# Deformable tokenizer: first image's coordinates spread by TensorE, hats and sampling in three parts, six stem banks, one image a coordinate transfer

## The edit

Seven things are changed together. `stem_cp` gets memory of its own. The stem uses a ring of six PSUM banks, and all twelve pieces are issued before the first offsets. The first image's coordinates take no transfer: VectorE masks them by tap (`masked`), TensorE multiplies by a 0/1 matrix (`pick`), which leaves x and y on 120 partitions in PSUM, and ScalarE reads the distances from there. The other images' coordinates come in one transfer each. The hats and products of images 0 to 2 are made in three parts; for image 0 VectorE makes the fifth product too and TensorE samples part by part. The transposes of an image's pixels are issued three images ahead, interleaved with the sampling, and ScalarE takes all of them out of PSUM (before, VectorE took four images). Sampling alternates between two pairs of banks; ScalarE's second part of y distances (tiles 3 and 4) of image n+2 is placed behind the first sampled half of image n.

```diff
-        stem_cp = [sampled[:].rearrange("c t n -> c (t n)")[:, g * GPIX:(g + 1) * GPIX] for g in range(GRPS)]
+        stem_cp = [m.sb(f"stem_cp{g}", [CH1, GPIX]) for g in range(GRPS)]
-        ps_cp = [m.ps(f"ps_cp{u}", [CH1, BANK]) for u in range(2)]
+        ring = m.ps("ring", [P, CP_RING * BANK])                      # CP_RING = 6
+        ps_pt = banks[2:4]
+        ps_smp = [[banks[4][0:CH1], banks[5][0:CH1]], [banks[0][0:CH1], banks[1][0:CH1]]]
+        def parts(n):
+            if n == 0:
+                return [(0, 1), (1, 3), (3, KT)]
+            return [(0, 2), (2, KT - 1), (KT - 1, KT)] if n < 3 else [(0, KT)]
 # transfers
+            load(pick[:], A["pick"], pix_in)
-                for k, (a, b) in enumerate(((first, first + 1), (first + 1, first + GRP))):
-                    sp.dma_start(coords_b[:, a:b]..., offD[a:b]....partition_broadcast(PT)).then_inc(coords_in[2 * g + k], 16)
+                for n in range(max(1, first), first + GRP):
+                    sp.dma_start(coords_b[:, n]..., offD[n:n + 1]....partition_broadcast(PT)).then_inc(coords_in[n - 1], 16)
 # TensorE
+            def pick_coords():
+                pe.wait_ge(masked_done, 1)
+                pe.wait_ge(cp_copied, GRPS * CP_PIECES)
+                for bank, cols in ((4, slice(PT, 2 * PT)), (0, slice(0, PT))):
+                    for h in range(2):
+                        last = pe.matmul(banks[bank + h][0:PT, 0:HALF_SMP], pick[:, cols], masked[...], start=True, stop=True)
+                    last.then_inc(picked, 1)
             stem_channels(0, range(CP_PIECES))
-            stem_channels(1, range(2))
+            stem_channels(1, range(CP_PIECES))
             offsets(0)
-            stem_channels(1, range(2, 4))
             offset_sums(0)
-            stem_channels(1, range(4, CP_PIECES))
+            stem_pixels(0)
+            pick_coords()
             offsets(1)
-            for n in range(IMGS):
-                stem_pixels(n)
+            sample_first(0)
+            stem_pixels(1)
             offset_sums(1)
-            warm_up(pe, ps_dcn, ident, 4)
+            sample_first(1)
+            stem_pixels(2)
+            sample_first(2)
+            stem_pixels(3)
-            for n in range(IMGS):
+            for n in range(1, IMGS):
                 sample(n)
+                if n + 3 < IMGS:
+                    stem_pixels(n + 3)
 # ScalarE, main loop
             for n in range(IMGS):
                 if n + AHEAD < IMGS:
-                    distances(n + AHEAD)
-                samples(n)
+                    distance_x(n + AHEAD)
+                    distance_y(n + AHEAD, 0, 3)
+                samples(n, 0)
+                if n + AHEAD < IMGS:
+                    distance_y(n + AHEAD, 3, KT)
+                samples(n, 1)
+                if n + 3 < IMGS:
+                    stem_pixels(n + 3)
 # GpSimd
-            for n in range(IMGS):
-                pool.wait_ge(haty_done, n + 1)
+            for n in range(1, IMGS):
+                pool.wait_ge(haty_done, parts_before(n + 1))
 # VectorE, one part of an image's hats
+            def hat_part(n, i):
+                a, b = parts(n)[i]
+                dve.wait_ge(absy_done, parts_before(n) + i + 1)
+                dve.tensor_scalar(y[:, a:b, :], y[:, a:b, :], 1.0, 1.0, ALU.min, ALU.subtract).then_inc(haty_done, 1)
+                if i < len(products(n)):
+                    a, b = products(n)[i]
+                    dve.tensor_tensor(w, w, coords_b[:, n, 1, :]...to_broadcast([PT, b - a, SMP]), ALU.mult).then_inc(wts_done, 1)
```

More of the change, by code:

```diff
@@ L67 @@
 HAT_RING = 4
+CP_RING = 6
 AHEAD = 2
@@ L263, in tokenizer @@
         stem_pt = m.sb("stem_pt", [PT, IMGS, KT, CH1])
-        ps_cp = [m.ps(f"ps_cp{u}", [CH1, BANK]) for u in range(2)]
+        ring = m.ps("ring", [P, CP_RING * BANK])
+        banks = [ring[:, b * BANK:(b + 1) * BANK] for b in range(CP_RING)]
         ps_off = m.ps("ps_off", [P, BANK])
-        ps_pt = [m.ps(f"ps_pt{u}", [PT, BANK]) for u in range(2)]
-        ps_smp = [m.ps(f"ps_smp{u}", [CH1, BANK]) for u in range(2)]
+        ps_pt = banks[2:4]
+        ps_smp = [[banks[4][0:CH1], banks[5][0:CH1]], [banks[0][0:CH1], banks[1][0:CH1]]]
+        picked_x, picked_y = (ring[0:PT, b * BANK:(b + 2) * BANK].rearrange("p (h s) -> p h s", s=BANK)[:, :, 0:HALF_SMP]
+                              for b in (4, 0))
         ps_dcn = m.ps("ps_dcn", [TP, BANK])
@@ L274, in tokenizer @@
             "cp_mm cp_copied cp_done off_mm off_copied off_summed off_done off_stored")
[L275 to L279, removed]
+        coords_in = [m.sem(f"coords_in{n}") for n in range(1, IMGS)]
+        pt_done, pt_mm, absx_done, hatx_done, absy_done, haty_done, wts_done, wts_last = m.sems(
+            "pt_done pt_mm absx_done hatx_done absy_done haty_done wts_done wts_last")
         smp_mm, smp_copied, dcn_mm, tokens_copied, tokens_done, ident_set = m.sems(
@@ L283, in tokenizer, with products, parts_before, products_before @@
         GCOLS = GRP // 2 * PIX
-        def arrival(n):
-            return 2 * (n // GRP) + (n % GRP > 0)
+        def parts(n):
+            if n == 0:
+                return [(0, 1), (1, 3), (3, KT)]
+            return [(0, 2), (2, KT - 1), (KT - 1, KT)] if n < 3 else [(0, KT)]
+        def products(n):
+            if n == 0:
+                return parts(0)
+            return parts(n)[:2] if n < 3 else [(0, KT - 1)]
+        def parts_before(n):
+            return sum(len(parts(i)) for i in range(n))
+        def products_before(n):
+            return sum(len(products(i)) for i in range(n))
         @run_on(nc.sync)
@@ L366, in stem_pixels @@
                 last.then_inc(pt_mm, 1)
+            def pick_coords():
+                pe.wait_ge(pix_in, 16 * 2)
+                pe.wait_ge(masked_done, 1)
+                pe.wait_ge(cp_copied, GRPS * CP_PIECES)
+                for bank, cols in ((4, slice(PT, 2 * PT)), (0, slice(0, PT))):
+                    for h in range(2):
+                        last = pe.matmul(banks[bank + h][0:PT, 0:HALF_SMP], pick[:, cols],
+                                         masked[:, h * TAPS // 2:(h + 1) * TAPS // 2, :].rearrange("c t q -> c (t q)"),
+                                         start=True, stop=True)
+                    last.then_inc(picked, 1)
@@ new lines, in sample_tile, with sample_first @@
+            def sample_tile(n, k, h):
+                rows = PT if k < KT - 1 else PT_LAST
+                return pe.matmul(ps_smp[n % 2][h][:, 0:HALF_SMP], stem_pt[0:rows, n, k, :],
+                                 wts[n % HAT_RING][0:rows, k, h * HALF_SMP:(h + 1) * HALF_SMP],
+                                 start=k == 0, stop=k == KT - 1)
+            def sample_first(part):
+                if part == 0:
+                    pe.wait_ge(pt_done, 1)
+                    pe.wait_ge(absx_done, 1)
+                pe.wait_ge(wts_done, part + 1)
+                for k in range(*parts(0)[part]):
+                    for h in range(2):
+                        last = sample_tile(0, k, h)
+                        if k == KT - 1:
+                            last.then_inc(smp_mm, 1)
@@ L368, in sample @@
             def sample(n):
-                pe.wait_ge(pt_done[n // GRP], n % GRP + 1)
-                pe.wait_ge(wts_done, n + 1)
-                pe.wait_ge(wts_last, n + 1)
+                pe.wait_ge(pt_done, n + 1)
+                starts = {a: i for i, (a, b) in enumerate(products(n))}
                 for h in range(2):
-                    if n > 0:
-                        pe.wait_ge(smp_copied, 2 * n + h - 1)
+                    if n >= 2:
+                        pe.wait_ge(smp_copied, 2 * (n - 2) + h + 1)
@@ L376, in sample @@
                     for k in range(KT):
[L377 to L380, removed]
+                        if h == 0 and k in starts:
+                            pe.wait_ge(wts_done, products_before(n) + starts[k] + 1)
@@ L381, in sample @@
+                        if h == 0 and k == KT - 1:
+                            pe.wait_ge(wts_last, n)
+                        last = sample_tile(n, k, h)
                     last.then_inc(smp_mm, 1)
@@ new lines, in distance_x @@
+            def distance_x(n):
+                if n == 0:
+                    act.wait_ge(pix_in, 16 * 2)
+                    act.wait_ge(picked, 1)
+                else:
+                    act.wait_ge(coords_in[n - 1], 16)
+                x = coords_b[:, n, 1, :]
+                src = picked_x if n == 0 else x
+                act.activation(x.rearrange("p (h s) -> p h s", h=2) if n == 0 else x, src, ACT.Abs, bias=pix_xy[:, 0:1]
+                               ).then_inc(absx_done, 1)
@@ L447, in distances, with distance_y @@
                 if n >= HAT_RING:
                     act.wait_ge(smp_mm, 2 * (n - HAT_RING + 1))
-                for k in range(KT):
-                    last = act.activation(wts[n % HAT_RING][:, k, :], coords_b[:, n, 0, :], ACT.Abs,
```

(77 more changed lines are left out.)

63 lines of the change are left out of this document (33 added, 30 removed).

## The program it belongs to

```python
def _L0_tok_ref(x, ...):
    h = conv2d(x, stem_w, stem_b, 4)            # 96x96 pixels -> 24x24, 96 channels
    h = leaky_relu(batchnorm(h, ...))
    offset = conv2d(h, off_w, off_b, 4)         # 2 x 16 taps for each of 6x6 positions
    h = deform_conv(h, offset, dcn_w, dcn_b)    # bilinear samples of h at (tap + offset), then 16 taps x 96 -> 192
    h = leaky_relu(batchnorm(h, ...))
    return h.reshape(B, C, Ho * Wo).transpose(0, 2, 1)
```

## Where the time went without the edit

| what | us |
|---|---|
| median of 3 executions (372.81 to 376.33) | 373.8 |
| the profiled execution, its own time | 376.15 |
| its span on the slowest core, core 4 (all cores 366.8 to 374.8) | 374.8 |
| TensorE busy (80% of the span) | 301.5 |
| VectorE busy (64%) | 238.8 |
| ScalarE busy (42%) | 158.3 |
| POOL busy (37%) | 138.4 |
| tokenizer: from the start to its last VectorE instruction | 98.5 |

### One profiled run, no edit

How to read it: one execution, slowest core, us unless ns; L and a number is a source line. 1 busy time by engine, 2 the same in 40 slices (tenths; PEclk the granted TensorE clock), 3 DMA queues, 4 the chain that set the end, 5 groups by cost and what they waited for, 6 DMA issues and landing times. The chain is left out here.

```text
span 374.8 us, 4350 instructions; the slowest of 8 cores (366.8 to 374.8 us)
## 1 busy us (share of the span) xinstructions
PE 301.5 (80%) x1520; PEld 208.8 (56%) x1520; DVE 238.8 (64%) x390; ACT 158.3 (42%) x313; POOL 138.4 (37%) x83
## 2 busy tenths in 40 slices
PE   7866889999788049859485666789879889999997
PEld 6344558777664027425232323667668758877666
DVE  1557999941353079496699997459460489538662
ACT  2537968420045335852554551252315133334310
POOL 0004476540030199594399992052020082000000
PEclk9886899999998559975989999999899999999999
DMA  7674681000199588129386300000000000000000
GB/s 151 152 142 100 165 193 38 26 26 0 50 266 206 107 208 170 32 42 166 52 104 115 80 0 0 2 0 2 1 2 1 2 0 2 2 0 1 2 0 24
DMA packets 16280, 24.66 MB, mean 66 GB/s; under 512 B 4470, under 2 KB 14425, under 8 KB 15827
## 3 DMA queue, kind: packets, MB, share of 16 engines
q1 hardware_dynamic: 16259, 24.38, 31.2%
HBM read 24.04 MB, written 0.33 MB: 65 GB/s over the span
## 5 line engine op out<-in xcount | busy, mean ns | idle before, releaser
L988 POOL TENSOR_TENSOR mb_bu<-mb_du,mb_b_row 128x864 f32<-128x864 f32 x32 | 63.6, 2019 | 32.3 <-DMA mb_b_row<-bc_scratch 21.5
L836 PE MATMUL mb_ps_y<-mb_prod,ident 128*128 128x512 f32 (+1 forms) x88 | 41.8, 606 | 40.3 <-DVE mb_prod L1042 40.3
L935 ACT ACTIVATE mb_hs<-mb_delta,mb_a_neg 128x288 f32<-128x288 f32 x96 | 43.0, 491 | 39.5 <-DVE mb_prod L1042 32.9
L836 PEld LDWEIGHTS mb_ps_y<-mb_prod,ident 128*128 128x128 f32 x88 | 17.2, 212 | 63.4 <-DVE mb_prod L1042 49.8
L493 POOL TENSOR_TENSOR tok_wts<-tok_wts,tok_coords_b 96x576 f32<-96x576 f32 x8 | 30.2, 3772 | 49.7 <-DVE tok_wts L557 49.7
L1034 DVE TENSOR_TENSOR_SCAN mb_hs<-mb_hs,mb_bu 128x864 f32<-128x864 f32 x22 | 42.9, 1948 | 8.8 <-POOL mb_bu L988 8.7
L378 PE MATMUL tok_ps_smp<-tok_wts,tok_stem_pt 120*96 120x288 f32 (+1 forms) x160 | 42.4, 423 | 3.4 <-POOL tok_wts L493 2.1
L378 PEld LDWEIGHTS tok_ps_smp<-tok_wts,tok_stem_pt 120*96 120x96 f32 (+1 forms) x160 | 26.8, 170 | 18.2 <-issue 7.3
L450 ACT ACTIVATE tok_wts<-tok_coords_b,tok_pix_xy 120x576 f32<-120x576 f32 x40 | 27.4, 762 | 0.0
L1042 DVE TENSOR_TENSOR mb_prod<-mb_hs,mb_c_row 128x864 f32<-128x864 f32 x22 | 23.3, 1057 | 2.7 <-DMA mb_c_row<-bc_scratch 1.9
L1686 PE MATMUL exp_ps<-exp_feat,w_exp_w 96*128 96x288 f32 x96 | 24.7, 411 | 0.2 <-DVE exp_hh L1837 0.2
(11 more groups left out here) (329 smaller groups left out, 552.4 us busy)
## 6 DMA issues: line engine op xcount, KB each, us to landing
mb_b_row<-bc_scratch SPq DMA_DIRECT2D x32, 144.0 KB, 5.1
mb_c_row<-bc_scratch SPq DMA_DIRECT2D x32, 144.0 KB, 4.9
tok_coords_b<-offset_scratch SPq DMA_DIRECT2D x2, 1620.0 KB, 14.3
w_exp_w<-in_e_w SPq DMA_DIRECT2D x1, 2304.0 KB
tok_w_dcn<-in_dcn_w SPq DMA_DIRECT2D x1, 1152.0 KB, 9.6
w_mlp_w<-in_ffn_w SPq DMA_DIRECT2D x2, 576.0 KB
tok_coords_b<-offset_scratch SPq DMA_DIRECT2D x2, 540.0 KB, 6.6
tok_patches<-in_patches SPq DMA_DIRECT2D x6, 168.0 KB, 4.8
```

The costliest lines, as they stand in the source:

```text
L836: last = pe.matmul(ps_y[:, at_cols], ident[:], flat(x)[:, at_cols], start=n == 0, stop=n == UNITS - 1)
L935: last = act.activation(hs[n % HS_RING][:, k * TOK:(k + 1) * TOK], delta[d][:, k, :], ACT.Exp, scale=a_neg[:, k, s:s + 1])
L988: pool.tensor_tensor(bu[n % RING][:], du[d][:], b_row[n % ROW_RING][:].unsqueeze(1).to_broadcast([P, DT, TOK]), ALU.mult).then_inc(bu_done, 1)
```

## Timing with the edit

Run time went down by 2.8%.

The changed kernel takes 363.86 us, the median of 4 executions (362.81 to 365.48). The kernel before, run beside it, gave 373.8 us. The ratio is 0.9724 with a 95% interval of 0.9651 to 0.9798, that is 10.3 us of 373.8; the two medians differ by 9.9 us. The forecast of 368.5 us had the direction and half the size, and its range (365 to 372) does not hold the time.

The account below looks back on a forecast made before the run. It took TensorE to bound the tokenizer's second half. An earlier start of 9.4 us, less 2.5 for the parts, plus 0.9 won back, less 2.5 for transposes, gave 373.8 - 5.3 = 368.5 us, range 365.0 to 372.0.

Parts of the forecast that it names:

- The stretch that sets the end: Tokenizer's second half, 56 to 98 us: TensorE busy 40.5 of 42 us, so its beginning sets the end.
- The start of the hats: Ahead of TensorE's bound stretch: image 1's coordinates land near 25.4 us, some 9.4 us before their use at 34.84.
- the parts "give back about 2.5 us": Hats and products to image 2: POOL starts behind VectorE's products, losing about 2.5 us; image 2 ready near 43.2.
- won back by sampling in parts: Start of TensorE's bound stretch: sampling in parts recovers some of the wait, about 0.9 us.
- The transposes: In the bound stretch TensorE also transposes two images, 2 x 1.26 = 2.5 us more.
- The way to the other side: Coordinate transfers of images 1 to 3 land together near 34 us; stretch starts as before, about 376.5 us; slower 0.05.

## Looking back

### Why the forecast had the direction but half the size

The main cause of the outcome is that the hats start earlier. Image 1's distances begin at 26.44 us instead of 34.19 (means of the eight cores), and this 7.75 us reaches the end undiminished; with 2.3 us that the making of images 1 and 2 in parts gains, less 0.3 for all else, the tokenizer ends 9.75 us earlier. The kernel takes 363.9 instead of 373.8 us (ratio 0.9724, 0.9651 to 0.9798). The changed kernel and three variants of it that keep the parts, with image 1 starting anywhere from 26.44 to 33.98 us, all took 62.6 to 63.0 us from there to the end of the stage.

**The stretch that sets the end.** The forecast said that TensorE bounds the second half of the tokenizer and that the gain is how much earlier this stretch begins. That held: 42 us of it hold 40.8 us of TensorE work at a granted clock of 1.00 (40.5 before), it begins 10.57 us earlier on the one core compared of each kernel, and the stage ends 9.92 us earlier there.

**The start of the hats, 9.4 us forecast, 7.75 us measured.** The size was near, the mechanism only half right, so the nearness is partly luck. The forecast let the landing of image 1's transfer set the start. In the changed kernel ScalarE finds these coordinates there; it comes late because its program first evicts the transposes of image 2, which TensorE issues behind the second of the three parts of image 0's sampling. So image 0's chain sets the start. With image 0's coordinates put back on a transfer, image 1 started 7.5 us later without waiting for its own, and the kernel took 369.3 us. With the stem back in two banks it started 5.0 us later (367.6 us, a part of it slower clock in the stem), with one transfer for images 1 to 3 it started 2.8 us later (365.0 us) and did wait for the transfer. The three sum to 15.3 us, twice the gain: they are chains that end near one another, and the latest counts, so none has a share of its own.

**The step that failed: the parts "give back about 2.5 us".** The forecast reckoned that POOL, placed behind VectorE's products, would finish image 2 later, 2.5 us more than the 15.4 us from image 1's landing before, and that its end sets TensorE's start but for about 0.9 us won back by sampling in parts: 1.6 us lost in all. The runs show the other sign. From image 1's distances to the end of image 2's POOL product the changed kernel takes 14.4 us on every core, 1.0 less than before: VectorE begins image 1's hats 2.1 us behind its distances instead of 4.1, as the first part needs two tiles only, and POOL's product takes 1.55 us where it took 3.77 beside VectorE's. And POOL's end no longer decides when TensorE starts, for the changed code waits for POOL's product at the fifth tile alone: on one core image 2's sampling starts at 39.34 us, its POOL product at 39.83. With images 1 and 2 made whole the stretch from image 1's distances to the end of the stage is 65.1 us, with the parts 62.8, so they gain 2.3 us.

What pays is that TensorE and VectorE both begin on the first tiles. With whole images TensorE stands idle for 6.4 us and, on a core on which image 1's distances start at 26.9 us in both kernels, begins image 1 at 35.46 instead of 31.39 us. It then samples it in 7.0 to 7.3 us, at a granted clock of 0.64 to 0.79 from 36 to 44 us. With POOL kept quick and only the sampling held back until the whole image was ready, the 2.3 us were lost (65.35). With whole images and 27 idle products in the gap the clock stayed at 1.00, sampling took 5.07 us, and 1.1 of the 2.3 us came back; there VectorE set the pace, which ended image 3's product 19.87 us behind image 1's distances against 18.55 with parts. (The kernels took 369.4 us with whole images, 368.3 with the sampling held back and 365.6 with the idle products, the changed kernel 363.9; their starts differ by up to 1.6 us, which the stretch leaves out.) The parts do not spare TensorE the slow clock: in the changed kernel image 1's sampling takes 6.8 to 8.4 us, at a granted clock of 0.50 to 0.75 from 32 to 36 us, but it begins 4 us sooner. On three cores this still costs some 0.4 us; the others wait for VectorE anyway.

**The transposes, 2.5 us forecast, about 0.6 us measured.** A row with a count of 10 was taken for one image; it is two images of five transposes. In the changed kernel one image's five take 0.57 us, and the next sampling starts 0.41 us behind their start. The bound stretch as a whole, with the transposes of two images in it, grew by 0.65 us.

**All else behind the start.** The kernel with images 1 and 2 whole took 65.1 us from image 1 to the stage's end, the kernel before 64.8: transposes between the samplings, the second pair of sampling banks and all else behind the start but the parts come to 0.3 us together. That small sum hides terms of both signs. With the gap filled the kernel with whole images took 64.0 us, 0.8 less than before, where TensorE had waited for POOL's product, which ended 1.26 us behind VectorE's; the slow clock behind the unfilled gap adds 1.1. The second pair of banks, the split y distances and image 0's own parts were not tried by themselves.

**The sum.** Forecast: 9.4 for the start, less 1.6 for the parts (2.5 less 0.9), less 2.5 for the transposes, 5.3 us. Measured on the stage: 7.75 + 2.3 - 0.3 = 9.75 us. The sign of the parts is a swing of 3.9 us, the transposes and all else one of 2.2; the start took 1.65 us of it back.

**The way to the other side** was that the three transfers land together near 34 us. It did not come about: even one transfer for all three had image 1 started at 29.24 us on the mean. (The forecast's sum for that case, 373.8 + 2.5, is 376.3 us and not 376.5.)

### What to carry to other kernels

Where one engine bounds the second half of a stage, follow its first work back through every engine's program order: a start that waits for nothing in the trace may be held by an instruction ahead of it on its own engine. Do not reckon a pipeline as if the consumer starts when the last producer is done, if the change lets it start with the first part: look in the code for the place at which each wait stands. Price a gap in TensorE's work with the clock behind the gap, not with the gap alone. Check what a count in a row stands for (matmul records, one image or two) before it is multiplied.

### What the runs showed of the hardware

A POOL product of 96x576 takes 1.55 us when no VectorE product runs beside it and 3.77 us when it starts 0.05 us behind a VectorE product of 2.56 us (both with two inputs from SBUF); it then ends 1.26 us behind VectorE's end (2.56 - 0.05 + 1.26 = 3.77), as if it had done most of its work after waiting for VectorE. The VectorE product is not slowed: products of one and two tiles take 0.76 and 1.36 us with POOL idle, 0.60 us more a tile, by which four tiles take 2.56. The reverse is seen as well: a VectorE hat of 120x576 takes 0.46 us alone and 1.66 us when POOL is at work, ending 0.3 us after POOL. The Trainium skill, "SBUF — State Buffer", section "Who interferes with whom", says that a VectorE instruction with two SBUF inputs contends with a GpSimd instruction that reads SBUF, and that the ports the two share are an exclusive lock, so that the order of issue decides who blocks; the trace agrees, with 3.77 against 1.55 us.

Behind 6.4 us without work TensorE sampled one image in 7.0 to 7.3 us, behind 3.3 us in 6.75 us on six cores and in 7.9 us on two, and behind 0.5 to 0.7 us, with 27 idle products ahead of them, in 5.07 us. On core 2 of these runs the granted clock was 0.75, 0.79 and 1.00 in the stretch from 36 to 44 us; the two levels behind these means are 1.2 and 2.4 GHz. In the changed kernel TensorE was idle for only 2.3 to 2.5 us ahead of image 1, on some cores for 0.8 us more within it, and its sampling still took 6.8 to 8.4 us, at a granted clock of 0.50 to 0.75 from 32 to 36 us.

The same instructions ahead of image 0's distances took 2.17 us on some cores and 3.6 to 4.0 us on others of one run, at granted clocks of 0.94 and 0.67 from 16 to 20 us (core 2 of the changed kernel, core 7 of the kernel with whole images). Within the run with whole images, image 0's distances start up to 1.8 us apart and image 1's up to 2.5 us, which is why the runs are compared from image 1's start on; from there the eight cores of a run agree within 0.6 us (0.9 us with the sampling held back, 1.2 us with 14 idle products).
